# Graph attention over 64 heads: one query product for two heads, scores of two tiles side by side, and the output product at another place

### What does this kernel compute?

```python
def gat_layer(x, graph, W, b):
    h = x @ W
    s = jnp.einsum('bnd,bmd->bnm', h, h) * graph
    s = jnp.where(s == 0.0, NEG_INF, s)
    a = jax.nn.softmax(s, axis=2)
    return jnp.einsum('bnm,bmd->bnd', a, h) + b
heads = jax.vmap(lambda W, b: gat_layer(flow_x, graph, W, b))(Wh, bh)
H, B, N, D = heads.shape
cat = jnp.moveaxis(heads, 0, 2).reshape(B, N, H * D)
x = jax.nn.leaky_relu(cat, negative_slope=0.01)
out = gat_layer(x, graph, W_out, b_out)
return jax.nn.leaky_relu(out, negative_slope=0.01)
```

### What was edited?

For heads, the query product of an even head now makes the query of that head and of the next one, each on one half of the partitions; odd heads have no query product. x is transposed whole onto both halves of the partitions (two banks for each batch where there was one). The two tiles of a step are four apart (one from each half of the rows), and their matmuls alternate: each tile lies on one half of the partitions. For an output unit, the doubled sums are copied to x's place. The output product of a head stands at the end of the step, and VectorE adds its result one step later; VectorE takes both products and the floor ahead of the late maximum. The diff, cut to its core:

```diff
+    def half_of(u, side):
+        return side ^ (units[u][2] % 2 if kind(u) == HEAD else 0)
+
+    def duo(u):
+        return heads_before[u] // 2
+
     def tile_of(t):
         p = t // 2
-        return p // STEPS_IN, 2 * (p % STEPS_IN) + (1 - t % 2)
+        return p // STEPS_IN, p % STEPS_IN + TPH * half_of(p // STEPS_IN, t % 2)
 
...
-        if j == 1 and kind(u + 1):
+        if j == 1 and (kind(u + 1) == OUTPUT or kind(u + 1) == HEAD and units[u + 1][2] % 2 == 0):
             return "query", u + 1
...
-        gram, head_b = sb("gram", [P, HEADS, P]), sb("head_b", [P, HEADS])
+        gram, head_b = sb("gram", [P, HEADS // 2, 2, C]), sb("head_b", [P, HEADS])
         bias = sb("bias", [P, C])
-        x_t = sb("x_t", [P, 2, HALF])
+        x_t = sb("x_t", [P, 2, N])
         sums = sb("sums", [P, 4, HALF])
-        q = sb("q", [P, 2, N])
+        q = sb("q", [P, 2, 2, HALF])
...
             def query(u):
-                xs = x_t[:, batch(u) % 2, :] if kind(u) == HEAD else sums[:, batch(u) % 4, :]
                 if kind(u) == HEAD:
-                    wait_taken(pe, "x_t", units.index((HEAD, batch(u), 0)), 0)
-                    pe.wait_ge(grams_in, 2)
+                    for half in range(2):
+                        wait_taken(pe, "x_t", units.index((HEAD, batch(u), 0)), half)
+                    pe.wait_ge(grams_in, 8)
+                    for half in range(2):
+                        rows = slice(half * C, (half + 1) * C)
+                        bank, full = bank_for("query", u, half)
+                        pe.matmul(bank, gram[rows, units[u][2] // 2].rearrange("p a c -> p (a c)"),
+                                  x_t[rows, batch(u) % 2, at(0, half, HALF)], start=True, stop=True).then_inc(full, 1)
                 else:
                     wait_taken(pe, "out", units.index((HEAD, batch(u), HEADS - 1)), 0)
-                for half in range(2):
-                    rows = slice(half * C, (half + 1) * C)
-                    bank, full = bank_for("query", u, half)
-                    if kind(u) == HEAD:
-                        pe.matmul(bank, gram[rows, units[u][2], :], xs[rows, :], start=True, stop=True).then_inc(full, 1)
-                    else:
-                        pe.matmul(bank, k[f"dup{half}"][:, :], xs, start=True, stop=True).then_inc(full, 1)
+                    for half in range(2):
+                        bank, full = bank_for("query", u, half)
+                        pe.matmul(bank, k[f"dup{half}"][:, :], sums[:, batch(u) % 4, :], start=True, stop=True).then_inc(full, 1)
 
             def turn_x(u):
                 pe.wait_ge(paired_in, batch(u) + 1)
-                bank, full = bank_for("x_t", u, 0)
-                for t in range(TPH):
-                    last = pe.transpose(bank[:, at(0, t, P)], paired[:, t].rearrange("p a c -> p (a c)"), k["ident"][:, :])
-                last.then_inc(full, 1)
+                for half in range(2):
+                    bank, full = bank_for("x_t", u, half)
+                    for t in range(TPH):
+                        last = pe.transpose(bank[:, at(0, t, P)], paired[:, half * TPH + t].rearrange("p a c -> p (a c)"),
+                                            k["ident"][:, :])
+                    last.then_inc(full, 1)
 
...
-            def score(t):
-                u, i = tile_of(t)
-                slot, n = t % 2, t // 2
-                xs = x_t[:, batch(u) % 2, :] if kind(u) == HEAD else sums[:, batch(u) % 4, :]
-                for half in range(2):
-                    wait_taken(pe, "query", u, half)
-                wait_count(pe, taken[slot], n)
-                for half in range(2):
-                    rows = slice(half * C, (half + 1) * C)
-                    last = pe.matmul(S[:, slot, at(0, half, HALF)], q[rows, u % 2, at(0, i, P)], xs[rows, :],
-                                     start=True, stop=True)
-                last.then_inc(scored[slot], 1)
+            def score(p):
+                u, j = p // STEPS_IN, p % STEPS_IN
+                for half in range(2):
+                    wait_taken(pe, "query", u - 1 if kind(u) == HEAD and units[u][2] % 2 and kind(u - 1) == HEAD else
+                               u - 2 if kind(u) == HEAD and units[u][2] % 2 else u, half)
+                for side in range(2):
+                    wait_count(pe, taken[side], p)
+                for half in range(2):
+                    for side in range(2):
+                        rows = slice(side * C, (side + 1) * C)
+                        own = (q[rows, duo(u) % 2, half_of(u, side), at(0, j, P)] if kind(u) == HEAD
+                               else sums[rows, batch(u) % 4, at(0, j, P)])
+                        last = pe.matmul(S[:, side, at(0, half, HALF)], own, x_t[rows, batch(u) % 2, at(0, half, HALF)],
+                                         start=True, stop=True)
+                        if half:
+                            last.then_inc(scored[side], 1)
 
...
-                if out_unit(p) is not None:
-                    out(out_unit(p))
                 for t in (late(p - 2), early(p - 1)):
                     if 0 <= t < 2 * TOTAL:
                         turn_tile(t)
                 if p + 1 < TOTAL:
-                    score(late(p + 1))
-                    score(early(p + 1))
+                    score(p + 1)
                 if 0 <= p - GRAPH_FROM < TPH:
                     turn_graph(p - GRAPH_FROM)
                 name, u = side_work(p)
@@ -413,6 +423,8 @@
                     back(u)
                 elif name == "query":
                     query(u)
+                if out_unit(p) is not None:
+                    out(out_unit(p))
 
...
                 if p < TOTAL:
                     product(late(p))
+                if out_unit(p - 1) is not None:
+                    add_heads(out_unit(p - 1))
+                if p < TOTAL:
+                    product(early(p))
+                    flooring(p)
+                if j == 3 and kind(u - 2) == OUTPUT:
+                    take_output(u - 2)
                 if 1 <= p <= TOTAL:
                     maximum(late(p - 1))
-                if p < TOTAL:
-                    product(early(p))
-                if j == 3 and kind(u - 2) == OUTPUT:
-                    take_output(u - 2)
-                if p < TOTAL:
-                    flooring(p)
-                if j == 3 and kind(u - 2) == HEAD:
-                    add_heads(u - 2)
                 if p < TOTAL:
                     maximum(early(p))
...
-                    act.activation(q[:, u % 2, at(0, half, HALF)], bank, ACT.Copy).then_inc(free, 1)
+                    if kind(u) == HEAD:
+                        act.activation(q[:, duo(u) % 2, half, :], bank, ACT.Copy).then_inc(free, 1)
+                    else:
+                        act.activation(x_t[:, batch(u) % 2, at(0, half, HALF)], bank, ACT.Copy).then_inc(free, 1)
 
             def take_x(u):
-                bank, free = wait_filled(act, "x_t", u, 0)
-                act.activation(x_t[:, batch(u) % 2, :], bank, ACT.Copy).then_inc(free, 1)
+                for half in range(2):
+                    bank, free = wait_filled(act, "x_t", u, half)
+                    act.activation(x_t[:, batch(u) % 2, at(0, half, HALF)], bank, ACT.Copy).then_inc(free, 1)
 
```

More of the change, by code:

```diff
@@ L33 @@
 HALF = N // 2
+QUARTER = N // 4
 PAIRS = B // 2
@@ L171, in mix_part @@
         return (u, j) if kind(u) else (None, None)
-    take_banks(("x_t", 0), 1)
+    take_banks(("x_t", 0), 2)
     take_banks(("query", 0), 2)
     for p in range(END):
-        if out_unit(p) is not None:
-            take_banks(("out", out_unit(p)), 1)
         for t in (late(p - 2), early(p - 1)):
@@ L184, in attention_stream @@
         if name:
-            take_banks((name, u), 1 if name in ("x_t", "values") else 2)
+            take_banks((name, u), 1 if name == "values" else 2)
+        if out_unit(p) is not None:
+            take_banks(("out", out_unit(p)), 1)
     with ExitStack() as local:
@@ L212, in attention_stream @@
         y = sb("y", [P, NT, C])
-        paired = sb("paired", [P, TPH, 2, C])
+        paired = sb("paired", [P, NT, 2, C])
         scratch = nc.dram_tensor("st_scratch", [2, N], F32, kind="Internal").ap()
@@ L385, in _ @@
                     pe.wait_ge(w_taken, h // 4 + 1)
-                last = pe.matmul(S[:, h // 4, HALF + (h % 4) * P:HALF + (h % 4 + 1) * P], wt[:, h, :], wt[:, h, :],
+                last = pe.matmul(S[:, h // 4, HALF + (h % 4) * C:HALF + (h % 4 + 1) * C], wt[:, h, :], wt[:, h, 0:C],
                                  start=True, stop=True)
@@ L390, in _ @@
             query(0)
-            score(late(0))
-            score(early(0))
+            score(0)
             for p in range(END):
@@ L507, in _ @@
                 dve.wait_ge(grams_mm, g + 1)
-                dve.tensor_copy(gram[:, 4 * g:4 * g + 4, :],
-                                S[:, g, HALF:N].rearrange("p (h d) -> p h d", h=4)).then_inc(grams_in, 1)
```

(11 more changed lines are left out.)

### Where does the old version spend its time?

The page is one execution under the profiler, slowest core; times in us unless marked ns, Lnnn a source line. Parts: engine busy times, 40 slices in busy tenths (PEclk is TensorE's granted clock), DMA queues, the critical chain, the costliest instruction groups (busy, mean ns, idle before and its releaser), DMA issues. The chain is left out here.

```text
span 2671.0 us, 37522 instructions
## 1 busy us (share of the span) xinstructions
PE 2568.6 (96%) x13403; PEld 1313.6 (49%) x13403; DVE 2096.3 (78%) x3205; ACT 1702.3 (64%) x3108; POOL 1412.1 (53%) x382
## 2 busy tenths in 40 slices
PE   7999999999999999999999999999899999998876
PEld 4555555455455555545554545545434444444444
DVE  7988898888889889898888989987374546457447
ACT  6777777777777777777777777776201144344556
POOL 6777777677777777777776767666410100000100
PEclk9999999999999999999999999999899999999988
DMA  4000000000000000000000000000100000000000
GB/s 111 11 11 13 9 9 10 12 9 9 13 9 9 13 9 9 13 9 13 9 13 13 9 13 9 13 9 1 28 1 1 1 1 5 1 5 5 5 5 13
DMA packets 106636, 30.48 MB, mean 11 GB/s; under 512 B 96150, under 2 KB 97238, under 8 KB 106454
## 3 DMA queue, kind: packets, MB, share of 16 engines
q1 hardware_dynamic: 106454, 28.08, 5.1%
HBM read 25.70 MB, written 2.36 MB: 11 GB/s over the span
## 5 line engine op out<-in xcount | busy, mean ns | idle before, releaser
L663 POOL TENSOR_SCALAR st_floor_l<-st_tiles 128x1024 bf16<-128x1024 f32 x288 | 1305.7, 4534 | 522.4 <-DVE st_tiles L427 522.4
L551 ACT ACTIVATE turned<-st_turn 128x512 f32<-128x512 f32 x1152 | 625.0, 598 | 423.4 <-PE st_turn L325 423.3
L427 DVE TENSOR_TENSOR st_tiles<-st_S,graph 128x1024 f32<-128x1024 f32 x576 | 702.9, 1220 | 164.9 <-PE st_S L316 162.9
L544 ACT ACTIVATE st_tiles<-st_tiles,st_neg_max 128x1024 f32<-128x1024 f32 x576 | 666.3, 1157 | 10.7 <-DVE st_neg_max L440 10.4
L325 PEld LDWEIGHTS st_turn<-ident,st_tiles 128*128 128x128 f32 x4608 | 493.3, 141 | 257.2 <-issue 129.6
L325 PE MATMUL st_turn<-ident,st_tiles 128*128 128x128 f32 x4608 | 578.9, 278 | 5.7 <-ACT st_tiles L544 4.6
L316 PE MATMUL st_S<-st_x_t,st_q 64*128 64x512 f32 x2048 | 510.1, 615 | 2.0 <-ACT st_q L557 1.2
L348 PE MATMUL st_mix<-turned,x_cur 128*64 128x512 f32 x2048 | 495.9, 605 | 0.0
L440 DVE CUSTOM_DVE_ANT_0 st_tiles<-st_tiles,st_floor_e 128x1024 f32<-128x1024 f32 x288 | 352.5, 1224 | 7.6
L440 DVE CUSTOM_DVE_ANT_0 st_tiles<-st_tiles,st_floor_l 128x1024 f32<-128x1024 f32 x288 | 350.9, 1218 | 0.0
L348 PEld LDWEIGHTS st_mix<-turned,x_cur 128*64 128x64 f32 x2048 | 124.1, 136 | 329.9 <-issue 286.4
(11 more groups left out here) (172 smaller groups left out, 2171.1 us busy)
## 6 DMA issues: line engine op xcount, KB each, us to landing
st_scale<-st_scratch SPq DMA_DIRECT2D x128, 128.0 KB, 3.3
graph<-in_adj SPq DMA_DIRECT2D x8, 512.0 KB, 8.5
x_cur<-in_x SPq DMA_DIRECT2D x8, 256.0 KB, 4.7
out<-x_cur SPq DMA_DIRECT2D x8, 256.0 KB, 2.6
la_w<-in_L_gnn_weight SPq DMA_DIRECT2D x6, 256.0 KB, 4.3
st_scratch<-st_row_inv SPq DMA_DIRECT2D x64, 4.0 KB
st_head_w<-in_L_gnn_Wh SPq DMA_DIRECT2D x2, 256.0 KB, 3.8
st_out_w<-in_L_gnn_W_out SPq DMA_DIRECT2D x1, 256.0 KB, 10.8
```

The costliest lines, as they stand in the source:

```text
L427: dve.tensor_tensor(tiles[:, t % RING, :], S[:, slot, :], k["graph"][:, i, :], ALU.mult).then_inc(taken[slot], 1)
L544: act.activation(tiles[:, t % RING, :], tiles[:, t % RING, :], ACT.Exp, bias=neg_max[:, u % 4, i:i + 1], scale=-1.0, accum_out=row_sum[:, ...
L551: act.activation(weights_t[:, u % 2, g * TPH:(g + 1) * TPH, at(0, i, P)], bank.rearrange("p (t n) -> p t n", t=TPH), ACT.Copy).then_inc(fr ...
L663: pool.tensor_scalar(floor_l[:, p % 2, :], tiles[:, late(p) % RING, :], 0.0, NEG_HEADS, ALU.is_equal, ALU.mult).then_inc(floor_l_in, 1)
```

### What were the times without the change?

| what | before |
|---|---|
| median time | 2673.74 us |
| profiled execution, its own time | 2672.79 us |
| its span | 2671.0 us |
| TensorE busy in the span | 2568.6 us (96%) |
| VectorE busy | 2096.3 us (78%) |
| ScalarE busy | 1702.3 us (64%) |
| GpSimd busy | 1412.1 us (53%) |
| granted clock, mean | 0.982 of full |

### Did it help?

The edit cost 0.92% of the run time.

The changed kernel takes 2693.4 us (median of 5 runs, 2691.95 to 2698.72) against 2665.8 us (5 runs, 2664.89 to 2675.52; the 2673.74 us given ahead was the median of the first three of these): 27.6 us more, a ratio of 1.0092 (95% interval 1.0074 to 1.011). It is slower, where faster was forecast. The profiled execution has a span of 2696.9 us where it was 2671.0.

The account below looks back on a forecast made before the run. TensorE was taken to bound the attention stream: 30.7 us of queries saved, less 6 (about 5 for transposes, about 1 for the start), takes 25 us off 2674 us. Expected 2650 us, 2640 to 2675 in 8 cases of 10.

Parts of the forecast that it names:

- The saving: In the attention stream, the query products of 32 odd heads leave TensorE's list: 32 x 0.96 = 30.7 us go.
- The slack: VectorE's first product starts about 0.8 us later; some tenths of a microsecond remain at the tightest place, so nearly no stall.
- The rival: Lost slack: ScalarE's evictions hold the transposes back 1 us in each of 72 units, 2721 us; slower had chance 0.12.
- The scores: TensorE's eight score instructions, 1.91 us, gain nothing, as the new order alternates between row halves the same way.
- The output product: On TensorE, the output product only changes place; the transposes of its step come 0.96 us earlier.
- The start: The start of the attention stream costs about 1 us more, an estimate.
- The sum: Over the whole kernel, 30.7 - 6 = 25 us are saved, giving 2650 us.
- the seven later batches' transposes of x: A second half of transposes for each batch on TensorE: 4 x 8 more cost about 5 us.

### Why was the prediction wrong?

**The main cause.** The two tiles of a step, scored side by side, are finished together and handed to VectorE together. In a kernel with the old layout, without the odd heads' query products and with VectorE's new order, making that hand-over joint took the time from 2651.2 to 2692.4 us: 41.2 us, more than the saved query products had won (26.4 us when they were left out of the kernel before and nothing else was changed, with the even heads' queries in their place, so that the output is not the reference's). Before, the first of the two tiles was finished when half of a step's scores were done, and VectorE began 1.17 us after they did; now it begins 2.06 us after (scores from 927.39 us, the product from 929.45). What hangs on VectorE's step comes later by as much: with the hand-over joint, the scaled copy that frees the mixing's bank, and ScalarE's evictions behind the maxima and exponentials, each began 0.86 us later behind the scores (the copy 1.73 in place of 0.87 us, the evictions 1.74 in place of 0.88). TensorE, which had no wait in the steady stream, then waits at three places: 15.2 us for the evictions in the query, 16.5 us for the scaled copy ahead of the mixing of the values, and 8.9 us for evictions in the product back through the head's weights. No run hands the tiles over one by one in the changed kernel's own layout, so what that layout would then gain is open.

**The saving.** The prediction took 32 queries at 0.96 us, 30.7 us. The mechanism was right and the size a little off: 26.4 us were won alone, 0.83 us for each of the 32; a step with a query took 6.57 us and one without 5.72, which gives 0.85. The 0.96 us from start to start held 0.1 us that the scores in front of it gave up: they hold TensorE for 1.82 us ahead of a query and 1.92 ahead of a mixing.

**The slack.** The prediction saw that VectorE would begin about 0.8 us later (0.9 was measured), that the late maximum would reach ScalarE later and that VectorE's step with the reciprocal is longer than TensorE's without a query. Then it said that some tenths of a microsecond of slack were left at the tightest place, so nearly no stall. This step failed: 40.6 us of waits stood in the steady stream. It looked for the lateness at the transposes alone, and left out two other users of what comes late: the mixing, whose single bank is emptied by VectorE at the end of just that long step, and the query and the product back, which take banks that ScalarE empties last. A step without a query was 6.33 us in place of 5.72, so of the 0.85 us that the query's absence should have won there, 0.24 were left, and the query that remained lost 0.66.

**The rival.** The prediction's way to the other side named ScalarE's evictions as what would hold TensorE back, by 1 us in each of 72 units. The direction was right. The evictions hold back the query and the product back, not the transposes, and 16.5 of the 40.6 us of waits are VectorE's.

**The scores.** The prediction said that the scores gain nothing from the new order, as they alternate between the two row halves in either. Eight instructions span 1.99 us in both kernels: this held.

**The output product and VectorE's order.** With the output product put back in front of the transposes the changed kernel needed 5 us more (profiled spans of 2702.0 and 2696.9 us), with the same waits; its place was not the cause. VectorE's new order alone, in the kernel without the odd heads' queries, cost 4.7 us (2646.5 to 2651.2, medians of two sets of runs; 3.4 between the profiled spans). With the late maximum put back between the two products the changed kernel became slower still (a profiled span of 2706.2 us): the waits in the query and the product back went, and the scores waited for the early product in their place.

**The start.** About 1 us was given for it; 10.3 us were lost by the first mixing. The joint hand-over accounts for 2.5 us (first mixing at 52.19 us with it, at 49.74 without, in the old layout). The rest is read from the timeline and was not tried by itself: more transposes of x, more copies of the products of the weights, and TensorE's groups themselves, of which the first query took 2.08 us in place of 1.13 and the first scores 3.36 in place of 1.99.

**The sum.** -26.4 for the queries, +40.6 of waits, +3.1 for the seven later batches' transposes of x (1.02 us in place of 0.58), +10.3 at the start: +27.6 us, and 27.6 were measured. The terms come from different executions, and the profiled executions of the two kernels differ by 25.9 us, so that the sum agrees to the last digit is luck.

One remark on reading: from 700 to 1500 us TensorE was busy for 792.9 of 800 us, so its idle time shows 7 us, which is the mixing's wait; the queries lost another 7 there (21.6 us for fourteen, less 14 x 1.02) that count as busy. The page Perfetto Trace Analysis of the Trainium skill, in its section Identifying the Most-Contended Engine, says that the matmuls' busy share is not a good measure of how close TensorE is to its limit, because matmuls are pipelined. This trace agrees that the share misleads: 7 us of waits between the instructions of a query counted as busy.

### What carries over to other kernels?

Handing two buffers over together saved nothing on the engine that fills them (eight score instructions span 1.99 us either way) and took from the next engine the time by which the first was ready earlier, 0.86 us a step; where the one engine is full and the next is busy for nine tenths (716 of 800 us here), that time is the slack. Before taking work off the engine that sets the time, list every bank and buffer that it will ask for earlier, with who frees each one and when, and not only the inputs of its next large group. A saving is best tried alone first: here, leaving out the odd heads' query products and changing nothing else showed 26.4 us, which the hand-over chosen along with it then lost.

### What did the runs show of the hardware?

GpSimd's floor became shorter without being touched. The costliest groups on the page of the kernel before and on that of the changed one:

```profile
L663 POOL TENSOR_SCALAR st_floor_l<-st_tiles 128x1024 bf16<-128x1024 f32 x288 | 1305.7, 4534 | 522.4 <-DVE st_tiles L427 522.4
...
L680 POOL TENSOR_SCALAR st_floor_l<-st_tiles 128x1024 bf16<-128x1024 f32 x288 | 1044.8, 3628 | 797.0 <-DVE st_tiles L439 797.0
```

It took 4534 ns in the mean before and takes 3628 now, for the same operation on the same data; with VectorE's order alone changed it is 3.63 us as well. In the old order the floor began while VectorE's late maximum was under way (before: maximum at 906.30 us for 1.22, floor at 906.47 for 4.54); in the new one it begins beside a product and takes 3.63. The page SBUF — State Buffer of the Trainium skill, in its section Who interferes with whom, says that a VectorE instruction with two inputs in SBUF contends with a GpSimd instruction that reads SBUF. The page SBUF — State Buffer of the Trainium skill, in its section Summary: rules for kernel authors, says that the one that comes second is blocked until the first ends. The trace agrees where the floor comes second: the maximum has two such inputs, had 1.05 us left, and the floor took 0.91 us longer. Where the maximum comes second the rows differ from it: with the late maximum put back between the products, one that began 0.43 us after a floor of 3.63 us took 1.68 us (at 1007.48 us), far less than the floor's rest, and those that begin 1.7 us after a floor take 1.22 us as ever (changed kernel, floor at 904.29, maximum at 905.98).

TensorE was slow at the start: the first query took 2.08 us in place of 1.13 and the first scores 3.36 in place of 1.99, in a stretch where the rows give a granted clock of 1.00; only from 25 to 29 us do they give 0.85 and then 0.50. What the engine did before was wait: it was busy for 0.80 us of the two from 15 to 17 us, where it had been busy for 1.41. With the late maximum put back, the same query took 2.07 us and the first scores 3.76, and there the rows do give the lower of the clock's two levels (1.2 of 2.4 GHz): 0.53 from 15 to 17 us and 0.50 from 17 to 21, after 0.74 us of work in the two from 13 to 15. So the times in the changed kernel are like those at the lower clock, though its rows do not show that clock there. No run isolates this.
